# Half of a layout's transfers go from SP's queue to POOL's queue

**Profile.** How to read it: one execution, slowest core, us unless ns; L and a number is a source line. 1 busy time by engine, 2 the same in 40 slices (tenths; PEclk the granted TensorE clock), 3 DMA queues, 4 the chain that set the end, 5 groups by cost and what they waited for, 6 DMA issues and landing times.

```text
span 4874.2 us, 55657 instructions
## 1 busy us (share of the span) xinstructions
PE 3561.9 (73%) x19664; PEld 2058.8 (42%) x19664; DVE 2350.7 (48%) x6160; ACT 1699.9 (35%) x3889; POOL 1015.6 (21%) x1193
## 2 busy tenths in 40 slices
PE   4666766766667676676667786878868777886877
PEld 2433434334334343343434443453534445453444
DVE  3454554534555445454454454535445463544444
ACT  1221322312324123142223435344443444344344
POOL 1021021210212102112123232313212231221221
PEclk8776777767767677687767788978879897987988
DMA  1100001001000010000001212121120212112021
GB/s 73 17 3 12 5 3 16 0 3 16 3 14 3 3 16 3 14 3 3 14 13 45 53 27 56 36 51 36 40 57 19 55 40 56 36 40 57 19 46 28
DMA packets 101266, 125.98 MB, mean 26 GB/s; under 512 B 23539, under 2 KB 88309, under 8 KB 100726
## 3 DMA queue, kind: packets, MB, share of 16 engines
q1 hardware_dynamic: 89462, 91.82, 9.3%
q0 software_dynamic: 11520, 30.44, 2.3%
HBM read 33.73 MB, written 4.19 MB: 8 GB/s over the span
## 4 chain that ended last, share of the span: by engine, by line
PE 57%; DVE 14%; ACT 10%; issue 6%; DMA 6%; POOL 3%; SPq 3%; POOLq 0%; DVEq 0%; ACTq 0%
PE banks L1719 6%; PE banks L1681 5%; PE banks L1670 4%; PE banks L1692 4%; PE banks L1707 3%; PE banks L1466 3%; PE banks L1654 2%; ACT e_raw_scores L798 2%; PE banks L1460 2%; PE banks L1655 2%; DMA b_key_parts<-arena 2%; PE banks L1519 2%; DMA e_mixed_odd<-e_raw_scores 2%; SPq L462 2%; PE banks L1507 2%
## 5 line engine op out<-in xcount | busy, mean ns | idle before, releaser
L1238 DVE TENSOR_TENSOR e_hidden<-banks,e_hidden_table 128x448 f32<-128x448 f32 (+15 forms) x512 | 354.6, 724 | 436.3 <-PE banks L1681 431.6
L804 ACT ACTIVATE e_hidden<-e_hidden 128x448 f32<-128x448 f32 (+15 forms) x512 | 317.3, 655 | 466.8 <-DVE e_hidden L1238 463.2
L489 POOL TENSOR_TENSOR rstd<-var_plus_eps,constants 128x4 f32<-128x4 f32 x64 | 65.2, 1019 | 1690.9 <-DVE var_plus_eps L952 1690.9
L1692 PE MATMUL banks<-e_hidden,weights_e 128*64 128x32 f32 (+15 forms) x2048 | 325.5, 446 | 0.4 <-DVE e_row_max L1247 0.4
L573 POOL TENSOR_TENSOR e_mixed_odd<-e_mixed_odd,weights_e 128x160 f32<-128x160 f32 (+7 forms) x256 | 195.4, 781 | 613.3 <-PE banks L1681 611.8
L573 POOL TENSOR_TENSOR e_mixed_even<-e_mixed_even,weights_e 128x32 f32<-128x32 f32 (+7 forms) x256 | 138.3, 552 | 767.9 <-PE banks L1681 764.9
L798 ACT ACTIVATE e_raw_scores<-banks 128x512 f32<-128x512 f32 (+3 forms) x512 | 194.5, 435 | 263.4 <-PE banks L1670 256.7
L1681 PE MATMUL banks<-e_mixed_odd,weights_e 64*128 64x256 f32 (+7 forms) x1024 | 197.9, 511 | 110.7 <-DMA e_mixed_odd<-e_raw_scores 110.3
L1670 PE MATMUL banks<-e_queries_keys 64*128 64x384 f32 (+3 forms) x1024 | 236.6, 560 | 56.5 <-ACT e_raw_scores L798 28.4
L1091 DVE TENSOR_REDUCE row_max<-banks 128x1 f32<-128x512 f32 (+3 forms) x512 | 216.4, 485 | 126.3 <-PE banks L1492 122.5
L1490 PE MATMUL banks<-b_key_parts,b_query_parts 128*128 128x512 bf16 (+3 forms) x512 | 162.0, 336 | 152.9 <-DMA b_key_parts<-arena 145.0
(11 more groups left out here) (297 smaller groups left out, 7669.7 us busy)
## 6 DMA issues: line engine op xcount, KB each, us to landing
e_projection_chunks<-w_proj_dram POOLq DMA_DIRECT2D x80, 256.0 KB, 3.1
e_mixed_odd<-e_raw_scores SPq DMA_DIRECT2D x32, 256.0 KB
e_mixed_odd<-e_raw_scores SPq DMA_DIRECT2D x32, 240.0 KB
e_mixed_odd<-e_raw_scores SPq DMA_DIRECT2D x32, 224.0 KB
e_mixed_odd<-e_raw_scores SPq DMA_DIRECT2D x32, 208.0 KB
e_mixed_even<-e_raw_scores SPq DMA_DIRECT2D x32, 192.0 KB
e_mixed_even<-e_raw_scores SPq DMA_DIRECT2D x32, 176.0 KB
e_mixed_even<-e_raw_scores SPq DMA_DIRECT2D x32, 160.0 KB
```

The costliest lines, as they stand in the source:

```text
L804: A(hid, hid, ACT.Gelu).then_inc(e_gelu, 1)
L1238: V_.tensor_tensor(e_hidden[:, n % 4, :, 0:w], PS[:, k:k + 2, 0:w], e_hidden_table[:, :, at:at + w], ALU.add).then_inc(e_hadd, 1)
L1692: ins = mm(PS[at:at + 64, 4 + g % 2, 0:width(ib, g)], W["e_mix_back"][:, P * half + at:P * half + at + 64], e_hidden[:, n % 4, half, 0:wid ...
```

**Old kernel.**

| what | value |
|---|---|
| time of the profiled execution | 4876.04 us |
| its span | 4874.2 us |
| mean granted TensorE clock | 0.783 |
| PE busy | 3561.9 us, 73% |
| DVE busy | 2350.7 us, 48% |
| ACT busy | 1699.9 us, 35% |
| POOL busy | 1015.6 us, 21% |
| chain that ended last, by engine | PE 57%, DVE 14%, ACT 10%, issue 6%, DMA 6%, POOL 3%, SP's queue 3% |
| layout transfers, KB each, by block | 0: 16 to 64; 1: 80 to 128; 2: 144 to 192; 3: 208 to 256 |

**Task.**

```python
scores = einsum('bhid,bhjd->bhij', q, k) * scale
kerple = -p * log1p(a * dist)
combined = concatenate([transpose(scores, (0, 2, 3, 1)), kerple_t], axis=-1)   # 32 channels
hdn = gelu(dot(combined, w1) + b1)
refined = transpose(dot(hdn, w2) + b2, (0, 3, 1, 2))
weights = softmax(where(causal, scores + kerple + refined, -inf), axis=-1)
out = einsum('bhij,bhjd->bhid', weights, v)      # heads joined, then times w_o
```

**Patch.** SP issues the transfers of the even groups only. A new function on POOL issues those of the odd groups, with four semaphores of its own: for block 0 of the first batch behind the zeros, for block 0 of the others at their first pair, for blocks 1, 2 and 3 behind the bias additions of pair 4, 7 and 7 of the block before. `mix` waits for the two transfers of its parity in its quarter. ACT waits for both sets where it waited for one.

```diff
+        e_dma_pool = [sem(f"e_dma_pool{q}") for q in range(4)]
...
-                for g in range(GROUPS):
+                for g in range(0, GROUPS, 2):
                     sp.dma_start(mixed(ib, g, 0, n[g]),
                                  raw_scores(ib)[QROWS * g:QROWS * (g + 1), :, 0:n[g]]).then_inc(e_dma[g // 4], 16)
...
+            def layout_odd(b, ib):
+
+                pool.wait_ge(e_evac, group(b, ib, 16))
+                if ib >= 2:
+                    pool.wait_ge(e_tp, turned(b, ib - 1))
+                elif b:
+                    pool.wait_ge(e_tp, turned(b - 1, ib + 3))
+                for g in range(1, GROUPS, 2):
+                    n = width(ib, g)
+                    pool.dma_start(mixed(ib, g, 0, n),
+                                   raw_scores(ib)[QROWS * g:QROWS * (g + 1), :, 0:n]).then_inc(e_dma_pool[g // 4], 16)
+
...
             zeros(0, 0)
+            layout_odd(0, 0)
             for b, ib, p in SLOTS:
                 if b and ib == 0 and p == 0:
                     for i in range(11, 16):
                         add_round(b, i)
                         if i == 11:
                             load_chunk(b, 4)
+                    layout_odd(b, 0)
                 for g in (2 * p, 2 * p + 1):
                     bias(b, ib, g)
                 if ib == 0 and p == 0:
                     zeros(b, 1)
+                if p == (4, 7, 7, 8)[ib]:
+                    layout_odd(b, ib + 1)
...
                     for q in range(4):
-                        act.wait_ge(e_dma[q], 64 * (stage(b, ib - 1) + 1))
+                        act.wait_ge(e_dma[q], 32 * (stage(b, ib - 1) + 1))
+                        act.wait_ge(e_dma_pool[q], 32 * (stage(b, ib - 1) + 1))
...
-                pe.wait_ge(e_dma[g // 4], 64 * (stage(b, ib) + 1))
+                if g % 2 == 0:
+                    pe.wait_ge(e_dma[g // 4], 32 * (stage(b, ib) + 1))
+                else:
+                    pe.wait_ge(e_dma_pool[g // 4], 32 * (stage(b, ib) + 1))
```

**Outcome.** Faster: a run takes 0.64% less time than it did.

The kernel after took 4853.6 us (median of 20 runs, 4838.48 to 4877.42 us) against 4884.34 us (20 runs of the kernel before, 4866.98 to 4896.29 us). The ratio is 0.9936 with a 95% interval of 0.9923 to 0.9950: 24 to 38 us faster, 30.7 us between the medians.

A forecast was written before the change was run, and what follows sets the result against it. The prediction took TensorE in the second loop, stopped by layout transfers at block heads, as the bound. Waits 64 us shorter, with 12 us given back, made about 52 us less: 4832 us, range 4775 to 4892 us.

The forecast's parts named there:

- One queue leaves bandwidth unused, and SP's issues are held up: Block heads: while PE stands, transfers move 65 GB/s, engines 39% busy, against 162 GB/s at 67% with POOL's queue beside a layout.
- 3 us off each even wait and 5 us off each odd one, 64 us: Heads of third and fourth blocks: 1.6 times the rate shortens PE's layout waits, 8 x 8 = 64 us in all.
- The competition of each queue's later groups: Block heads: each queue's later groups compete with the four first ones PE needs, so less than half was taken off.
- The odd transfers for the second block leave late, which costs 12 us: During the first block, odd transfers leave later than SP's did, close to their need: 1 to 2 us a batch back.
- The way to the other side: POOL's issues slow or blocked, biases late, waits unshortened: 8 us a batch, 4950 us worst, 4910 likely; slower 0.18.

**Why the time was 4853.6 us.**

**The main cause.** PE stands at the head of the third and fourth row blocks of each batch, that is before their first matmul on the new layout, until the first four layout transfers have landed, and with half of them on POOL's queue they land a little earlier: 12.9 to 13.2 us after the first issue instead of 14.1 to 14.4 us in the fourth blocks, 9.6 to 10.0 us instead of 10.2 to 10.3 us in the third. The waits fell from 191.8 to 173.9 us, 17.9 us, nearly all of it over 16 heads. With the two queues, but every matmul waiting for all four transfers as before, they were 177.7 us and the kernel had 0.9956 (0.9940 to 0.9972) of the time before; with POOL issuing in the third and fourth blocks alone they were 175.0 us at 0.9975 (0.9960 to 0.9990); with POOL issuing in the first two blocks alone they stayed at 190.1 us, at 0.9999 (0.9980 to 1.0017). So it is the second queue in the last two blocks.

The size is shown less well than the place. The ratio of the change, 0.9936, says 24 to 38 us, and its waits account for 18 us. The last two blocks alone gave 12 us (5 to 20 us) and the first two nothing, which does not add up to the 31 us of the whole; the former was measured on another chip than the change was compared on, and no run tells whether that matters. The one pair of profiles is only 13.9 us apart, the one after being 9 us above the median of its kernel and the one before 8 us below. Added up by blocks, from the first layout transfer of each to that of the next, the third and fourth blocks were 20.6 us shorter, the first two of the first batch 2.9 us shorter, the second blocks of the other batches 13.5 us longer at the same work, the first blocks 0.9 us longer, and the part ahead of all of them, which the change does not touch, 4.6 us shorter. So 13 us between the waits and the medians (6 to 20 us by the interval) are not assigned, and stay open.

**"One queue leaves bandwidth unused, and SP's issues are held up": right.** In one head of a fourth block the DMA engines were 44% busy at 74 GB/s, after the change 92% at 128 GB/s. SP's eight issues took 19.54 us there, where its sixteen had taken 41.32 us, and POOL's eight took 4.77 us in another block, 0.60 us each where 0.54 us was said.

**"3 us off each even wait and 5 us off each odd one, 64 us": the step that was mis-sized.** It took the rate of the first four transfers to rise 1.6 times. In a fourth block they went from 60 to 65 GB/s, 1.1 times, while the rate of all transfers in the stall rose 1.7 times; the bytes that were added are mostly not the first four's. It was measured as 0.6 us off each even wait, at a third block (81.5 to 76.7 us over 8), and 1.4 us off each of the eight odd waits at a fourth block (110.3 to 97.2 us over 9 waits; the ninth, which the prediction put among them, is at the second block of the first batch and lost 1.8 us), 17.9 us in all. So the time inside the range is not the sum's merit: its main term was over three times too large, and the 12 us that it took back were not paid. The competition of each queue's later groups, which the prediction named, is the smaller part. Making POOL wait with its later groups until the first ones had landed did not help the long waits (13.8 us the longest, 170.2 us in all). With both queues holding theirs back the waits were 158.3 us, so the later groups cost 15.6 us, of the 46 us by which 64 us were too many. With nothing else in flight the four still took some 12 us in a fourth block: the engines were 96% busy for the first 4 us and 35% for the next 5.8 us.

By the Trainium skill (DMA: Bandwidth & Descriptors, section "Why a DMA increments its semaphore by 16 and not by 1"), a transfer runs on the largest number of engines up to 16 that divides the slowest dimensions of both sides. Here these are 8 and 128, so 8; SP's transfers would use the lowest-numbered half each time, and POOL's the two halves in turn. The traces agree with the 8: the semaphore of an SP transfer is updated once some 1 us after the issue and eight times as the data lands, and in a head of a fourth block one queue kept 44% of the engines busy, two queues 92%. By this rule three of the four first transfers share one half, which would be why the last two land so late. The trace does not tell which engine moved which packet, so this last step is not shown.

**"The odd transfers for the second block leave late, which costs 12 us": mis-sized, no cost can be measured.** With POOL issuing in the first two blocks alone the ratio was 0.9999 (0.9980 to 1.0017), and from the first transfer of a first block to that of the second it was 38.5 to 39.1 us before (second to last batch) and 39.0 to 39.1 us after, 0.9 us more in all. POOL had an idle stretch of 5.43 us behind its issues and a few bias additions.

**The way to the other side**, slow or blocked issues on POOL and late bias additions, did not come about: POOL was never held up by its queue. Its issues lasted 0.59 to 0.68 us, all 256 of them.

**What was not in the sum: finer waits, and a clock.** The change also let the first matmul start on two transfers instead of four. That finer wait is worth something without POOL: with SP issuing all 16 and only the semaphores split, the waits were 164.8 us and the ratio 0.9959 (0.9943 to 0.9976), because the third transfer lands 1.8 to 2.0 us before the fourth. In the waits the two gains don't add: on two queues the third lands only 0.2 to 0.4 us before the fourth, and taking the finer waits away again cost 3.8 us (173.9 to 177.7 us). And in the profiled pair a part was given back by the clock. The second block of a batch takes either 47 to 48 us or 52 us, at the same work (windows from its first layout transfer to the third block's; start and end, us, busy time and number of instructions of PE, its weight loads, DVE, ACT and POOL, PE's granted clock, DMA share, GB/s; before, then after):

```profile
2912.20:2960.00 47.80, 41.04 (x302) 27.38 (x300) 25.21 (x100) 27.30 (x78) 14.92 (x32) 0.82 0.26 65
3196.20:3248.60 52.40, 46.18 (x302) 30.64 (x300) 26.14 (x100) 27.52 (x78) 14.97 (x32) 0.75 0.25 59
```

```profile
3754.91:3807.18 52.27, 45.94 (x302) 30.42 (x300) 25.97 (x100) 27.49 (x78) 19.67 (x40) 0.75 0.27 59
3475.19:3522.37 47.18, 39.73 (x302) 26.41 (x300) 25.30 (x100) 27.16 (x78) 19.60 (x40) 0.87 0.31 65
```

Each pair of lines has the same 302 matmuls, and PE is busy 41.04 or 46.18 us with them, at a mean granted clock of 0.82 or 0.75. Before, 2 of the batches 2 to 8 had the long form, after 5; that is the 13.5 us by which the second blocks were longer. Without it this pair would have been 27 us apart. How many long second blocks the median executions had is not known.

**What to carry to other kernels.**

When PE waits for the first of a row of transfers, ask which transfers the wait is for and when the last of these lands, not how fast all of them go: here the rate rose from 74 to 128 GB/s in a stall that became only 1.4 us shorter. Try splitting the semaphore before adding a queue: letting the first matmul start on its own two transfers, with no other change, took 27.0 us off the waits where the second queue took 14.1 us (with the coarse waits kept). By their ratios, 0.9959 and 0.9956, the two were worth the same, so the simpler one is the one to try first. And look at the granted clock of the blocks behind a stall before trusting a sum of waits.

**What the runs showed of the hardware.**

**The second block has two lengths, by its clock, and more of the long ones where the stalls are shorter.** How often batches 2 to 8 had the long second block (52 us instead of 47 to 48), in one profile each, beside PE's waits for the layout in all:

```
kernel                                  waits at the heads   long second blocks
before                                       191.8 us               2 of 7
first two blocks on POOL                     190.1 us               3 of 7
SP alone, later groups held                  189.8 us               3 of 7
two queues, coarse waits                     177.7 us               6 of 7
third and fourth block on POOL               175.0 us               6 of 7
the change                                   173.9 us               5 of 7
POOL's later groups held                     170.2 us               7 of 7
finer semaphores alone                       164.8 us               6 of 7
later groups of both held                    158.3 us               5 of 7
```

Every kernel with the stalls as they were has 2 or 3, every one with shorter stalls 5 to 7. In the kernel before the two forms part in the first 10 us of this stretch (windows, columns as in the other windows):

```profile
2912.20:2922.00 9.80, 9.79 (x84) 7.51 (x84) 5.36 (x27) 3.31 (x9) 2.72 (x8) 0.84 0.36 72
...
3196.20:3206.00 9.80, 9.80 (x52) 7.20 (x50) 3.12 (x15) 2.66 (x7) 1.97 (x6) 0.50 0.35 71
```

PE is busy without a gap in both, and the granted clock is 0.84 in one, so mostly 2.4 GHz, and 0.50 in the other, 1.2 GHz; 84 matmuls are done in the one and 52 in the other. That shorter stalls bring the lower clock on is read from the table and was not tested by itself. Against it speaks that each row is one execution: three of the profiled ones with 6 or 7 long blocks were 11 to 19 us above the medians of their kernels, and those before and with the first two blocks on POOL 7 to 8 us below, so a part can be the draw; the rows of the finer semaphores and of both held, with 6 and 5, are within 1.3 us of their medians. Nor does it order the times: shortening the waits by 33.5 us, with the later groups of both held, gave 25 us (0.9948, 0.9928 to 0.9968), and the change, with as many long blocks, gave 31 us for 17.9 us.

**A layout transfer, from 8 partitions to 128, is slow even with little beside it.** With four of them in flight on one queue the rate over the head was 59 GB/s at 35% of the engines. Four of the same size on two queues had 111 GB/s at 96% in their first 4 us and 64 GB/s at 35% in the next 5.8 us. Of these, POOL's two (208 KB each) landed 6.6 to 7.5 us and 11.0 to 11.8 us after their issues. Another transfer on POOL's queue, 256 KB from DRAM to 128 partitions, landed 3.1 us after its issue (median of 80). The two kinds differ in where they read and in their shape, and no run changes one of these alone.
